# Mamba-2 layers and a quantised MLP on one core: decay products of two sequences in pairs on the two row halves of the array

## The chip, the core and the metric

The kernel runs on one core of a Trainium2 chip. The time is that of one execution on the device, in microseconds (us), and a kernel's time is the median of its runs. Engines are named as the profile names them: PE is TensorE, PEld its weight loads, DVE VectorE, ACT ScalarE, POOL GpSimd, SP the queue of transfers.

## What is computed

The input is x, 8 sequences of 1024 tokens with 256 values each. It is normalised, sent through two Mamba-2 layers (each with a residual), added to x, normalised again, and sent through three MLP blocks with quantised weights. The change touches the Mamba layers alone. Their core in the reference:

```python
zxbcdt = u @ in_w.T                      # z, xBC, dt
dt = softplus(dt + dt_bias)
xBC = silu(causal_conv1d(xBC) + conv_b)  # 4 taps per channel
dA = exp(dt * A)
state = dA_t * state + (dt_t * x_t) outer B_t
y_t = state . C_t                        # one step for each token
y = (y + D * xh) * silu(z)
y = y * rsqrt(mean(y * y) + EPS) * rms_w
return y @ out_w.T
```

The kernel computes the recurrence in chunks of 128 tokens. Inside a chunk, output i takes from input j the score (C_i . B_j) times the decay exp(cum_i - cum_j), where cum is the running sum of dt * A of one of the 8 heads. So each sequence and chunk needs 8 matrices of decays, 128x128 each: 1024 columns, two banks of 512.

## The kernel before

**Items and steps.** An item is one chunk of 4 sequences (b = 0 to 3): 8 chunks, 2 groups of 4 sequences, 2 layers, so 32 items. All engines walk the same list of items and meet only through semaphores. Each has a function `step(n, ...)` in which its order is written out by hand: the scan of item n is interleaved with the projections and the convolution of item n+1 and the start of item n+2. The Mamba part takes the first 1.8 ms of the program, the MLP the rest.

**The decay matrices.** The running sums are split in three bf16 parts and laid on partitions as `dstat` (stationary) and `dmov` (moving). A sequence uses 64 partitions: b even the partitions 0 to 63, b odd 64 to 127; `dmov[:, b // 2]` holds a pair of sequences, the first pair written by DVE (L1012), the second by POOL (L806). Decay product q of an item (`decays(n, q)`, L429) is one matmul 64 deep, 128 wide, 512 columns, for sequence b = q // 2 and heads 4 * (q % 2) to 4 * (q % 2) + 3. It goes to the bank `dbank[q % 2]`.

**What follows a product.** ACT takes the absolute value in the bank (L681), then exp of its negative (L683); DVE multiplies by the masked scores `gm` into `m` (L1055, function `weigh`). Product q may go out once `weigh` of q - 2 has read the bank, so the two banks alternate, and one product can be in ACT while the other is in DVE. All three engines take q in the order 0 to 7, each from its own place in its own step.

**Places.** PE issues q = 0 and 1 at the end of a step, behind the scores (L417); then come the transposes of item n+2 (L334) and the first half of the output product of item n (`result(n, 0)`, L512); q = 2; `square_sums` (L501); `project_dt` (L361); q = 3. In the next step: the first convolution tile's projection (`project_conv(n + 1, 0)`, L374), `turn_dt` (L368), q = 4, `turn_x` of sequence 0 (L442), the second half of the output product of the item before (`result(n - 1, 1)`, L512), q = 5, `project_conv` 1, `turn_x` 1 and 2, q = 6, `project_conv` 2, `turn_x` 3, `turn_b` (L448), q = 7, `carry` 0 and 1 (L462, two matmuls on each row half), `project_conv` 3, `carry` 2 and 3, `project_conv` 4, and then the outputs of the scan (L490, L494), 4 tiles of 16 small products, between them the projections for the gate.

**The chain through the engines there.** DVE's order is, in this stretch: `weigh` 3, moments of item n+2 (L145 and on), `scale_x` 0 (L1060, writes `dtx`), `weigh` 4, `convolve` 0 (L1039, L1041, L1043), `finish(n - 1, ..., 1)` (L1098, adds the product to `hres`), `scale_x` 1, `weigh` 5, `scale_x` 2, `convolve` 1, `scale_x` 3, `weigh` 6 and 7, `scale_c` 0 and 1 (L1065), `convolve` 2. PE's `turn_x` 1 writes `mix[0]`, which `finish` must have read. `carry` 0 needs `scale_x` 3; `project_conv` 4 needs `convolve` 2, which reads the same bank. ACT sits between: `raw_conv` (L643) moves a projection out of its bank for POOL's first tap (L836), `keep_b` (L688) copies B, `exp_carry` (L692) serves the carries. POOL has `to_end` (L845), its first taps and the decay of the state in one fixed order.

## Time and profile before

| | us |
|---|---|
| median of 3 runs | 2424.86 |
| the three runs | 2437.34, 2383.51, 2424.86 |
| the profiled execution, its own time | 2417.32 |
| its span, first to last instruction | 2415.5 |
| mean granted clock of TensorE in it | 0.906 |
| PE busy | 2113.9 (88%) |
| DVE busy | 1568.4 (65%) |
| ACT busy | 1266.1 (52%) |
| POOL busy | 935.1 (39%) |

The profile shows one execution. A busy time is the sum of what an engine's instructions take, and an idle stretch is put down to the instruction that ended it. The granted clock is the share of TensorE's full speed that the chip allowed: it has two levels, 1.00 (2.4 GHz) and 0.50 (1.2 GHz), and a value between them is a mean over a stretch. Matmuls overlap, so two of them stand for the time between the first one's start and the start of what comes next, not for the sum of their durations.

### The profile page before, as it was taken

The page shows a single profiled execution, that of the slowest core. Times are in us where ns is not written, and L with a number is a line of the kernel's source. Part 1 is how long each engine was busy: PE and PEld are TensorE (multiplying, and loading weights), DVE is VectorE, ACT ScalarE, POOL GpSimd, SP SyncE. Part 2 cuts the span into 40 slices and gives each one's busy share as a digit, 9 for nine tenths or more (in the row PEclk, how much of TensorE's full clock was granted, in tenths as well). Part 3 has the DMA queues.
Part 4 walks back from the last instruction along what each step waited for, and adds up shares of the span by engine and source line. Part 5 has one row for each costly group of instructions (what it writes and reads, how often), then busy time and mean ns, then how long its engine had stood idle before and what let it go on. Part 6 is the DMA issues. An engine that isn't in the chain of part 4 may idle for free. (4 is left out here: it accounts for less than half of the span.)

```text
span 2415.5 us, 37459 instructions
## 1 busy us (share of the span) xinstructions
PE 2113.9 (88%) x12544; PEld 1412.7 (58%) x12544; DVE 1568.4 (65%) x3503; ACT 1266.1 (52%) x2237; POOL 935.1 (39%) x840
## 2 busy tenths in 40 slices
PE   5899899999999998999898899999986688888887
PEld 4555555555555555565555555556553566766665
DVE  4666776566666655666656665666652688888886
ACT  3655565555555554566555665556641244444443
POOL 2455555445454543444444444444442111111110
PEclk8899999888898988999989998999996699999999
DMA  3011111000010011111101111001002111111110
GB/s 120 14 31 40 49 30 35 30 30 30 30 30 30 30 31 31 31 31 32 31 30 52 34 35 30 30 30 30 22 30 88 35 53 53 52 36 51 52 35 18
DMA packets 87250, 91.68 MB, mean 38 GB/s; under 512 B 4928, under 2 KB 82448, under 8 KB 87184
## 3 DMA queue, kind: packets, MB, share of 16 engines
q1 hardware_dynamic: 79360, 79.46, 10.1%
q10 hardware_dynamic: 7824, 11.37, 1.9%
q8 instruction: 38, 0.62, 0.1%
q14 instruction: 28, 0.23, 0.0%
HBM read 57.26 MB, written 25.17 MB: 34 GB/s over the span
## 5 line engine op out<-in xcount | busy, mean ns | idle before, releaser
L374 PE MATMUL L_front<-L_uhi,L_whi 128*128 128x512 f32 x576 | 275.9, 479 | 47.8 <-DVE L_xc L1043 47.5
L828 POOL TENSOR_TENSOR L_yg<-L_yg,L_sz 128x512 f32<-128x512 f32 x128 | 163.3, 1276 | 362.2 <-DVE L_yg L1070 362.2
L677 ACT ACTIVATE L_sz<-L_front,L_pbias 128x512 f32<-128x512 f32 x128 | 87.9, 687 | 356.8 <-PE L_front L374 356.8
L490 PE MATMUL L_ybank<-L_m,L_dtx 128*64 128x128 f32 x2048 | 257.1, 335 | 0.2 <-DVE L_yg L1070 0.2
L494 PE MATMUL L_ybank<-L_cs,L_state 64*64 64x128 f32 x2048 | 251.3, 327 | 0.0
L1555 POOL TENSOR_TENSOR M_rstd<-M_var,M_power 128x4 f32<-128x4 f32 x64 | 71.2, 1112 | 464.8 <-DVE M_var L156 464.8
L374 PE MATMUL L_front<-L_ulo,L_whi 128*128 128x512 f32 x576 | 245.9, 427 | 0.0
L374 PE MATMUL L_front<-L_uhi,L_wlo 128*128 128x512 f32 x576 | 245.6, 426 | 0.0
L836 POOL TENSOR_TENSOR L_xc<-L_xpad,L_vec 128x512 f32<-128x512 f32 x160 | 165.5, 1037 | 197.7 <-ACT L_xpad L643 197.3
L1055 DVE TENSOR_TENSOR L_m<-L_dbank,L_gm 128x512 f32<-128x512 f32 x256 | 172.3, 683 | 100.2 <-ACT L_dbank L683 100.2
L512 PE MATMUL L_mix<-L_wo,L_yg 128*128 128x256 f32 x1024 | 234.2, 382 | 0.8 <-DVE L_state L1078 0.8
L681 ACT ACTIVATE L_dbank<-L_dbank 128x512 f32<-128x512 f32 x256 | 149.3, 583 | 158.4 <-PE L_dbank L429 157.9
L1513 ACT ACTIVATE M_nrm<-M_lin,M_shift,M_rstd 128x256 f32<-128x256 f32 x192 | 92.7, 563 | 245.5 <-POOL M_shift L1563 245.5
L374 PEld LDWEIGHTS L_front<-L_uhi,L_whi 128*128 128x128 f32 x576 | 116.7, 203 | 158.9 <-DVE L_xc L1043 68.5
L845 POOL TENSOR_TENSOR L_wx<-L_dtx,L_decay 128x512 f32<-128x512 f32 x128 | 133.4, 1043 | 192.3 <-DVE L_dtx L1060 192.3
L512 PEld LDWEIGHTS L_mix<-L_wo,L_yg 128*128 128x128 f32 x1024 | 191.2, 192 | 25.5 <-issue 1.7
L490 PEld LDWEIGHTS L_ybank<-L_m,L_dtx 128*64 128x64 f32 x2048 | 113.8, 152 | 110.2 <-issue 106.0
L494 PEld LDWEIGHTS L_ybank<-L_cs,L_state 64*64 64x64 f32 x2048 | 110.4, 147 | 107.3 <-issue 107.3
L813 POOL TENSOR_TENSOR L_sq<-L_sq 128x512 f32<-128x512 f32 x96 | 123.6, 1288 | 111.9 <-ACT L_sq L696 107.8
L643 ACT ACTIVATE L_xpad<-L_front,L_pbias 128x512 f32<-128x512 f32 x160 | 109.8, 687 | 104.7 <-PE L_front L374 104.7
L683 ACT ACTIVATE L_dbank<-L_dbank 128x512 f32<-128x512 f32 x256 | 149.0, 582 | 8.1
L1039 DVE SCALAR_TENSOR_TENSOR L_front<-L_front,L_vec,L_xc 128x512 f32<-128x512 f32 x160 | 120.5, 753 | 33.7 <-POOL L_xc L836 33.7
(175 smaller groups left out, 4816.2 us busy)
## 6 DMA issues: line engine op xcount, KB each, us to landing
h<-L_hres SPq DMA_DIRECT2D x32, 512.0 KB, 3.0
L_hin<-in_x SPq DMA_DIRECT2D x16, 512.0 KB, 4.7
L_hres<-in_x SPq DMA_DIRECT2D x16, 512.0 KB, 3.9
L_cc<-L_xc ACTq DMA_DIRECT2D x64, 128.0 KB, 2.3
L_hin<-h SPq DMA_DIRECT2D x16, 512.0 KB, 4.7
L_hres<-h SPq DMA_DIRECT2D x16, 512.0 KB, 3.7
M_hin<-h SPq DMA_DIRECT2D x16, 512.0 KB, 3.8
M_xin<-in_x SPq DMA_DIRECT2D x16, 512.0 KB, 4.7
```

Source lines behind the costliest of these rows:

```text
L374: last = nc.tensor.matmul(to[:, :], ww[:, kd, tile * P:(tile + 1) * P], a[:, kd, :], start=i == 0, stop=i == len(passes) - 1)
L490: nc.tensor.matmul(to[half, at], dtx[:, b, 2 * t + odd, :], m[:, b, 2 * t + odd, :], start=True, stop=False, skip_group_check=True)
L494: last = nc.tensor.matmul(to[half, at], state[p][half, b, t, :], cs[half, b, t, :], start=False, stop=True, skip_group_check=True)
L512: last = nc.tensor.matmul(mix[1 - s][:, (b % 2) * DM:(b % 2 + 1) * DM], yg[:, t, b * P:(b + 1) * P], wo[layer][:, t, :], start=t == 0, sto ...
L681: nc.scalar.activation(dbank[q % 2][:, :], dbank[q % 2][:, :], ACT.Abs).then_inc(d_abs, 1)
L683: nc.scalar.activation(dbank[q % 2][:, :], dbank[q % 2][:, :], ACT.Exp, scale=-1.0).then_inc(d_exp, 1)
L813: nc.gpsimd.tensor_tensor(sq[:, 0, :], sq[:, 0, :], sq[:, t, :], ALU.add).then_inc(sq_added, 1)
L828: nc.gpsimd.tensor_tensor(yg[:, t, :], yg[:, t, :], sz[:, t, :], ALU.mult).then_inc(y_gated, 1)
L836: nc.gpsimd.tensor_tensor(xc[p][:, q, :].rearrange("p (b i) -> p b i", b=NB), xpad[:, q, :, 0:P], vector(layer, "conv_w", q * TAPS, 1).uns ...
L845: nc.gpsimd.tensor_tensor(wx[:, b, :, :], dtx[:, b, :, :], decay[p][:, b, :].unsqueeze(2).broadcast_to([P, NH, HD]), ALU.mult).then_inc(wx ...
L1039: nc.vector.scalar_tensor_tensor(acc, acc, weight(3), to, ALU.mult, ALU.add).then_inc(taps, 1)
L1055: nc.vector.tensor_tensor(m[:, b, 4 * half:4 * half + 4, :], dbank[half][:, :].rearrange("p (h i) -> p h i", i=P), gm[:, b, :].unsqueeze(1 ...
```

## The change

The four calls `decays(n, j)` of an item issue two matmuls each, one for each sequence of a pair: sequence 2 * (j // 2) on partitions 0 to 63 into `dbank[0]`, the next sequence on partitions 64 to 127 into `dbank[1]`, both for heads half j % 2. Product 2 * j + odd is now (sequence 2 * (j // 2) + odd, half j % 2), and DVE's `weigh` takes its sequence and half from that. The pair waits until both banks have been read (`m_done` at 8 * n + 2 * j). On PE the pair j = 1 stands where q = 3 stood (at the start of a layer ahead of `fold_bias`), j = 2 where q = 5 stood, j = 3 where q = 7 stood. On ACT, `exp_decay` 2 moves behind `keep_dt` of the next step, ahead of `exp_decay` 3; the rest of ACT's order and all of DVE's and POOL's stays.

```diff
--- before.py
+++ after.py
@@ -418,16 +418,18 @@
                                             cc[0:NS, b * P:(b + 1) * P], start=True, stop=True)
                 last.then_inc(g_done, 1)
 
-            def decays(n, q):
-                b, half = q // 2, q % 2
-                if q == 0:
+            def decays(n, j):
+
+                pair, half = j // 2, j % 2
+                if j == 0:
                     pe.wait_ge(dmov_done, n + 1)
-                elif q == 4:
+                elif j == 2:
                     pe.wait_ge(dmov2_done, n + 1)
-                wait(pe, m_done, 8 * n + q - 1)
-                rows = slice(ROWS * (b % 2), ROWS * (b % 2) + ROWS)
-                nc.tensor.matmul(dbank[half][:, :], dstat[rows, b // 2, :],
-                                 dmov[rows, b // 2, 4 * half:4 * half + 4, :], start=True, stop=True).then_inc(d_ready, 1)
+                wait(pe, m_done, 8 * n + 2 * j)
+                for odd in range(2):
+                    rows = slice(ROWS * odd, ROWS * odd + ROWS)
+                    nc.tensor.matmul(dbank[odd][:, :], dstat[rows, pair, :],
+                                     dmov[rows, pair, 4 * half:4 * half + 4, :], start=True, stop=True).then_inc(d_ready, 1)
 
             def turn_x(n, p, b):
 
@@ -529,35 +531,31 @@
                     project_z(n, t)
                 start_scan(n, p)
                 turn_u(n + 1, 1 - p)
-                decays(n, 2)
                 project_dt(n + 1)
-                decays(n, 3)
+                decays(n, 1)
 
             def start_scan(n, p):
                 scores(n, p)
                 decays(n, 0)
-                decays(n, 1)
 
             def step(n, layer, c, p):
                 more, more2 = follows(n, 1), follows(n, 2)
                 if more:
                     project_conv(n + 1, 0)
                     turn_dt(n + 1)
-                decays(n, 4)
                 turn_x(n, p, 0)
                 if follows_any(n):
                     result(n - 1, layer_of(n, layer, -1), 1)
-                decays(n, 5)
+                decays(n, 2)
                 if more:
                     project_conv(n + 1, 1)
                 turn_x(n, p, 1)
                 turn_x(n, p, 2)
-                decays(n, 6)
                 if more:
                     project_conv(n + 1, 2)
                 turn_x(n, p, 3)
                 turn_b(n, p)
-                decays(n, 7)
+                decays(n, 3)
                 carry(n, 0)
                 carry(n, 1)
                 if more:
@@ -587,15 +585,15 @@
                 if more2:
                     turn_u(n + 2, p)
                 result(n, layer, 0)
-                if more:
-                    decays(n + 1, 2)
                 square_sums(n)
+                if starts_layer(n + 2):
+                    decays(n + 1, 1)
                 if starts_layer(n + 2):
                     fold_bias(layer_of(n, layer, 2))
                 if more2:
                     project_dt(n + 2)
-                if more:
-                    decays(n + 1, 3)
+                if more and not starts_layer(n + 2):
+                    decays(n + 1, 1)
 
             front_part(0, 0)
             over_items(pe, step)
@@ -720,7 +718,6 @@
                 start_scan(n, p)
                 round_u(n + 1)
                 exp_decay(n, 1)
-                exp_decay(n, 2)
 
             def start_scan(n, p):
                 exp_sums(n, p)
@@ -730,6 +727,7 @@
                 more, next_layer = follows(n, 1), layer_of(n, layer, 1)
                 if more:
                     keep_dt(n + 1)
+                exp_decay(n, 2)
                 exp_decay(n, 3)
                 if more:
                     raw_conv(n + 1, next_layer, 1 - p, 0)
@@ -768,7 +766,6 @@
                     round_u(n + 2)
                 if more:
                     exp_decay(n + 1, 1)
-                    exp_decay(n + 1, 2)
                 if follows(n, 2):
                     if starts_layer(n + 2):
                         fold_weights(layer_of(n, layer, 2))
@@ -1048,11 +1045,11 @@
                                         tri[:, :].unsqueeze(1).broadcast_to([P, NB, P]), ALU.mult).then_inc(gm_done, 1)
 
             def weigh(n, q):
-                b, half = q // 2, q % 2
+                b, half, odd = 2 * (q // 4) + q % 2, q % 4 // 2, q % 2
                 dve.wait_ge(d_exp, 8 * n + q + 1)
                 if q == 0:
                     dve.wait_ge(gm_done, n + 1)
-                nc.vector.tensor_tensor(m[:, b, 4 * half:4 * half + 4, :], dbank[half][:, :].rearrange("p (h i) -> p h i", i=P),
+                nc.vector.tensor_tensor(m[:, b, 4 * half:4 * half + 4, :], dbank[odd][:, :].rearrange("p (h i) -> p h i", i=P),
                                         gm[:, b, :].unsqueeze(1).broadcast_to([P, NH // 2, P]), ALU.mult).then_inc(m_done, 1)
 
             def scale_x(n, p, b):
```

PE, from `turn_dt` to the second convolution tile's projection (the numbers behind `dbank`, `front` and `mix` are the bank's). Before:

```order
L368 MATMUL L_front0<-L_kept,L_dtT 128x128 x4
L97 REGISTER_ALU
L429 MATMUL L_dbank0<-L_dmov,L_dstat 128x512
L97 REGISTER_ALU
L442 MATMUL L_mix1<-L_kept,L_xc1 128x128 x4
L512 MATMUL L_mix0<-L_wo0,L_yg 128x256 x8
L97 REGISTER_ALU
L429 MATMUL L_dbank1<-L_dmov,L_dstat 128x512
L374 MATMUL L_front0<-L_uhi,L_whi 128x512
```

PE, the same place, now (the decay products stand on L431, `turn_x` on L444, the output product on L514):

```order
L368 MATMUL L_front0<-L_kept,L_dtT 128x128 x4
L97 REGISTER_ALU
L444 MATMUL L_mix1<-L_kept,L_xc1 128x128 x4
L514 MATMUL L_mix0<-L_wo0,L_yg 128x256 x8
L97 REGISTER_ALU
L431 MATMUL L_dbank0<-L_dmov,L_dstat 128x512
L431 MATMUL L_dbank1<-L_dmov,L_dstat 128x512
L374 MATMUL L_front0<-L_uhi,L_whi 128x512
```

Product 4 has moved from ahead of the 8 output products to behind them.

PE, from the second of the two `turn_x` to the product that feeds `carry`. Before:

```order
L442 MATMUL L_mix1<-L_kept,L_xc1 128x128 x4
L97 REGISTER_ALU
L429 MATMUL L_dbank0<-L_dmov,L_dstat 128x512
L385 ISA
L374 MATMUL L_front1<-L_uhi,L_whi 128x512
```

and behind the projection that begins there:

```order
L442 MATMUL L_mix0<-L_kept,L_xc1 128x128 x4
L446 REGISTER_ALU
L448 MATMUL L_mix1<-L_kept,L_xc1 128x128 x4
L97 REGISTER_ALU
L429 MATMUL L_dbank1<-L_dmov,L_dstat 128x512
```

PE, the end of that place, now (`turn_b` stands on L450, `carry` on L464):

```order
L444 MATMUL L_mix0<-L_kept,L_xc1 128x128 x4
L448 REGISTER_ALU
L450 MATMUL L_mix1<-L_kept,L_xc1 128x128 x4
L97 REGISTER_ALU
L431 MATMUL L_dbank0<-L_dmov,L_dstat 128x512
L431 MATMUL L_dbank1<-L_dmov,L_dstat 128x512
L456 REGISTER_ALU
L464 MATMUL L_mix0<-L_dmov,L_sel 128x512 x2
```

Product 6 has moved from ahead of the third convolution tile's projection to behind it, `turn_x` 3 and `turn_b`.

ACT, at that place, has in both kernels the same order; here as it now stands (L679 and L681 are abs and exp, L641 `raw_conv`, L686 `keep_b`):

```order
L679 ACTIVATE L_dbank0<-L_dbank0 128x512
L681 ACTIVATE L_dbank0<-L_dbank0 128x512
L635 REGISTER_ALU
L641 ACTIVATE L_xpad<-L_front1,L_pbias 128x4x128
L97 REGISTER_ALU
L686 ACTIVATE L_bt<-L_mix1 128x256
L678 REGISTER_ALU
L679 ACTIVATE L_dbank1<-L_dbank1 128x512
L681 ACTIVATE L_dbank1<-L_dbank1 128x512
```

Nothing moves on ACT here: product 6 is still taken ahead of `raw_conv` 2 and `keep_b`, product 7 behind them.

## Rows read from the trace of the kernel before

**Rows 1.** The page, part 1: busy time of each engine over the span.

```profile
PE 2113.9 (88%) x12544; PEld 1412.7 (58%) x12544; DVE 1568.4 (65%) x3503; ACT 1266.1 (52%) x2237; POOL 935.1 (39%) x840
```

**Rows 2.** Windows: the Mamba steps together, then three steps; the window, its length, busy times, PEclk.

```profile
59.50:1791.10 1731.60, 1578.23 (x9549) 991.74 (x9548) 1090.56 (x2169) 982.20 (x1736) 816.00 (x690) 0.91 0.10 32
1250.20:1303.10 52.90, 48.32 (x309) 30.92 (x308) 34.47 (x69) 31.52 (x56) 24.32 (x22) 0.97 0.12 35
1303.10:1357.00 53.90, 49.49 (x309) 31.36 (x308) 34.35 (x69) 31.71 (x56) 24.30 (x22) 0.94 0.11 34
1410.90:1471.80 60.90, 55.90 (x309) 34.16 (x308) 34.10 (x69) 31.62 (x56) 24.21 (x22) 0.83 0.10 30
```

**Rows 3.** Waits of PE over the span: engine, line, awaited; total us, times, longest.

```profile
PE L_mix L462 <- DVE L_dtx L1060: 71.5, 31, 2.3
PE L_front L374 <- DVE L_xc L1043: 47.5, 34, 4.5
PE L_mix L442 <- DVE L_hres L1098: 32.3, 30, 1.3
```

**Rows 4.** Timeline of PE in one step: start, us, tiles, count, idle before.

```profile
1304.11 0.59 PE L429 MATMUL L_dbank<-L_dmov,L_dstat 64*128 64x512 bf16 x2
1304.63 1.09 PE L334 MATMUL L_front<-L_kept,L_hin 128*128 128x128 f32 x8
...
1309.11 0.39 PE L429 MATMUL L_dbank<-L_dmov,L_dstat 64*128 64x512 bf16 x1
1309.43 1.05 PE L501 MATMUL L_ybank<-L_ones,L_sq 128*128 128x1 f32 x8
1310.34 0.40 PE L361 MATMUL L_front<-L_uhi,L_whi 128*8 128x512 f32 x1
...
1318.53 0.39 PE L429 MATMUL L_dbank<-L_dmov,L_dstat 64*128 64x512 bf16 x1
...
1321.53 1.09 PE L442 MATMUL L_mix<-L_kept,L_xc 128*128 128x128 f32 x8 [1.03 <-DVE L_hres L1098]
...
1328.06 0.61 PE L462 MATMUL L_mix<-L_dmov,L_sel 64*128 64x512 bf16 x4 [2.34 <-DVE L_dtx L1060]
1328.60 0.50 PE L374 MATMUL L_front<-L_uhi,L_whi 128*128 128x512 f32 x1
...
1332.90 0.80 PE L374 MATMUL L_front<-L_uhi,L_whi 128*128 128x512 f32 x1 [1.04 <-DVE L_xc L1043]
```

**Rows 5.** Timeline of ACT in the same step.

```profile
1314.59 0.58 ACT L681 ACTIVATE L_dbank<-L_dbank 128x512 f32<-128x512 f32 x1
1315.20 0.58 ACT L683 ACTIVATE L_dbank<-L_dbank 128x512 f32<-128x512 f32 x1
...
1318.95 0.58 ACT L681 ACTIVATE L_dbank<-L_dbank 128x512 f32<-128x512 f32 x1 [3.17 <-PE L_dbank L429]
...
1325.52 0.38 ACT L688 ACTIVATE L_bt<-L_mix 128x256 f32<-128x256 f32 x1 [0.27 <-PE L_mix L448]
1325.80 0.59 ACT L681 ACTIVATE L_dbank<-L_dbank 128x512 f32<-128x512 f32 x1
```

**Rows 6.** Timeline of DVE in the same step.

```profile
1308.67 1.29 DVE L961 TENSOR_TENSOR L_ulo<-L_front,L_uhi 128x512 fp32r<-128x512 f32 x2
...
1317.76 0.68 DVE L1055 TENSOR_TENSOR L_m<-L_dbank,L_gm 128x512 f32<-128x512 f32 x1
...
1320.60 0.87 DVE L1098 SCALAR_TENSOR_TENSOR L_hres<-L_mix,L_rrms,L_hres 128x256 f32<-128x256 f32 x2
...
1327.92 1.28 DVE L1055 TENSOR_TENSOR L_m<-L_dbank,L_gm 128x512 f32<-128x512 f32 x2
```

**Rows 7.** Windows just ahead of a fall of the clock, and the low stretch behind another.

```profile
1326.00:1329.40 3.40, 1.34 (x7) 0.79 (x8) 3.25 (x6) 1.68 (x4) 2.35 (x4) 1.00 0.91 301
1329.40:1336.20 6.80, 5.76 (x18) 2.91 (x16) 5.78 (x11) 4.34 (x9) 2.62 (x2) 0.50 0.00 0
1442.00:1462.50 20.50, 20.50 (x117) 10.69 (x116) 7.63 (x17) 5.80 (x10) 3.58 (x3) 0.50 0.06 13
```

## The prediction

> **What bounds the kernel now.** I read the page's busy times first, then windows by step, the waits of PE, and last the timelines of PE, ACT and DVE side by side in one step at full clock. PE is busy 88% of the span [rows 1], and in the 31 steps that prepare a next item 1578.2 of 1731.6 us [rows 2], so PE is the engine to relieve. But it is not always the one that ends last. Three waits stand in each step, all in the stretch between the first convolution tiles and the scan's outputs: for `hres`, for `dtx` and for `xc`, all on DVE [rows 3]. In the step at 1303 they are 1.03, 2.34 and 1.04 us [rows 4]. There the chain DVE -> PE -> DVE -> POOL -> DVE sets the pace, and whatever delays DVE ahead of the first wait arrives at the outputs in full; whatever PE saves ahead of it only makes the wait longer. From the outputs to the end of the step PE is busy without a gap worth naming, and the change touches nothing there. So the place to look at is small: is DVE earlier or later at `finish` (L1098), `scale_x` 3 and `convolve` 2?
>
> The second thing that the windows show is the clock. A step takes 52.9 us with a mean granted clock of 0.97, 53.9 with 0.94, 60.9 with 0.83 [rows 2]. Seven of the 31 steps are of the third kind (the first begins at 380, the last at 1410.9), and the layer change is long too. The clock fell at 1329.4 behind a stretch in which PE was busy 1.34 of 3.4 us, the wait for `dtx` [rows 7], and came back 6.8 us later. Where it falls just ahead of the outputs it stays at half for 20.5 us [rows 7], and that makes a 60.9 step. The idle time of PE before the outputs thus has a second price.
>
> **The change, part by part.** All times at full clock, in the step at 1304.11.
>
> *The pairs on PE.* Two products on the same rows took 1304.63 - 1304.11 = 0.52 us, a single one 1309.43 - 1309.11 = 0.32 [rows 4]. How two on different rows go is shown by `carry`: four such matmuls, two on each half, took 1328.60 - 1328.06 = 0.54 [rows 4], no more than two on one half. So I take 0.32 for a pair; the other end is 0.52. An item's products cost 0.52 + 6 x 0.32 = 2.44 before and 4 x 0.32 = 1.28 now: 1.16 us less, which over 31 steps would be 36 us if all of it counted.
>
> *What of it counts.* Up to the pair j = 2 PE saves 0.20 (first pair), 0.32 (q = 2) and 0.32 (q = 4), and q = 3 has become a pair at the same price. `project_dt` needs `ulo`, which DVE ends at 1308.67 + 1.29 = 1309.96 [rows 6], some 0.1 more until PE sees it; PE would be there at 1310.34 - 0.52 = 1309.82, so it gives back about 0.2. The pair j = 2 starts at 1318.53 - 0.62 = 1317.91. The other end, nothing given back, is 0.2 less.
>
> *Product 4 is late.* It used to be issued ahead of the eight output products, and ACT took it at 1314.59 [rows 5], 3.2 us before DVE wanted it at 1317.76 [rows 6]. Now it goes out behind them. From issue to ACT's start lie 1318.95 - 1318.53 = 0.42 [rows 4, 5], abs and exp take 2 x 0.61 (1314.59 to 1315.20 is one) [rows 5]. So DVE's `weigh` 4 can start at 1317.91 + 0.42 + 1.22 = 1319.55 and a little, instead of 1317.76: 1.8 us later. DVE takes its work in order, so `convolve` 0 and `finish` are 1.8 later too (1320.60 becomes 1322.4) [rows 6], and behind `finish` waits PE's `turn_x` 1: 1321.53 becomes 1323.3, and its wait grows from 1.03 to some 3.5 us [rows 4]. Queued behind `turn_x` 1 are `project_conv` 2, `turn_b` and the pair j = 3.
>
> *Product 6 is late.* ACT still takes it ahead of `raw_conv` 2, `keep_b` and product 7. It now comes behind `turn_b`. From `turn_x` 1 to ACT's start on the product behind `turn_b` were 1325.80 - 1321.53 = 4.27 us, of which 0.32 was product 6 itself and about 0.06 `keep_b` [rows 4, 5], so ACT begins product 6 at 1323.3 + 3.9 = 1327.2, ends it at 1328.4, then moves the projection (about 0.6, the same form as abs), B (0.28, from 1325.52 to 1325.80) [rows 5], and product 7 until 1330.6. DVE's `weigh` 6 and 7 began at 1327.92 and took 1.28 [rows 6]; the last ended at 1329.2, and would now end at 1331.3: 2.1 later. `scale_c`, `convolve` 2 and with it `project_conv` 4 follow (1332.90 [rows 4] becomes about 1334.9). The scale_x path by itself gives 1.8, so the step grows by 1.8 to 2.1; I take 1.9.
>
> *Products 2 and 3.* ACT takes 2 behind `keep_dt`, later by about 2 us, and DVE waits for it where it had it at hand; `weigh` 3 comes out within 0.2 of its place, since DVE waited there for `turn_dt` before. It is covered by `scale_x` 0 being ahead of the late product 4 anyway; bare it costs 0.2, inside the range. The wait for both banks costs nothing by itself: `weigh` 3 is done at about 1315.2, the pair j = 2 goes at 1317.9. At the layer's start, once, the bias waits for product 2: about 1 us.
>
> The sum at an unchanged clock: 31 x 1.9 = 59, bounds 31 x 1.6 = 50 and 31 x 2.3 = 71.
>
> *The clock.* PE's idle time ahead of the outputs grows from 4.4 us to 8 or more, in three or four pieces, and the new piece of 3.5 is longer than any of the others. I expect one more low stretch in most steps. Its price is read from the two short kinds of step: 53.9 - 52.9 = 1.0 us [rows 2]. So 31 x 1.0 = 31. Bounds: 0, and 31 x 2.9 = 90, when all of the work between the new wait and the pair j = 3 (2.9 us and more) runs at half clock and product 6 is later by as much. For the 60.9 steps I take the same number, as the last wait ahead of the outputs stays as long as it was.
>
> Sum: 2417.3 (the profiled execution, 1.8 of it around the span) + 59 + 31 = 2507. The median of the runs shown is 7.5 above that execution and the lowest 34 below it, so I stay with 2507.
>
> *A rule against the change.* The row says that a pair costs ACT four instructions, 2.4 us, and DVE two, and that these stand in the chain [rows 5, 6]. The Trainium skill says the same in general: a faster array does not empty its banks faster, and the copying out of PSUM may become the bottleneck ("TensorEngine Tiling (Array Packing)", PSUM Bottleneck). By that rule the 36 us of the array are not to be had here and the time does not fall; by the busy share of PE alone it would fall to 2381. The trace so far is with the rule.
>
> **The rivals.**
> 1. *Clock as before.* Only the chain grows: 2417 + 59 = 2476. For it: the falls were one for each step already, and a new one may only take the place of an old one. Against it: the new gap.
> 2. *The clock stays low through the whole stretch.* The clock is low from the new wait to the outputs, 2.9 us more in each step, and some six more steps go the way of the 60.9: 2417 + 59 + 90 + 6 x 7 = 2608. For it: 13 us in which PE would be idle for more than half. The Trainium skill tells of kernels whose every burst starts cold behind a wait ("TensorE: Matmul & The Clock Gate", HAM oscillation). That rule's case is this rival; the fall at 1329.4 [rows 7] agrees with it, the quick return in most steps does not.
> 3. *The long falls vanish (not slower).* The new gap of 3.5 us draws the fall to an earlier place, from which the clock is back before the outputs start. Then no step is of the 60.9 kind: 7 x 7.5 = 52 and about 8 at the layer change are won, against 59 lost: 2417. It decides if the clock is at full when the outputs start in all steps. For it: falls that came early were short. Against it: the wait for `xc` ahead of the last projection is still there.
> 4. *Packing pays.* If DVE were not late, PE would give 1.16 us per step: 2381. It needs product 4 through ACT before `scale_x` 0 ends; the rows leave 1.8 us missing.
> 5. *The halves do not run together.* A pair costs 0.52. Then three pairs ahead of product 4 give 0.2 each and DVE is 0.6 later: 2507 + 31 x 0.6 = 2526. Against it: the carries.
>
> **Chances.** Forecast 0.50, rival 1 0.18, rival 2 0.12, rival 3 0.11, rival 4 0.03, rival 5 0.06. The likeliest one's own range is 2475 to 2545. For 8 in 10 I go down to half of rival 3, 2446, and up to the lower part of rival 2, 2590. A measurement of this kernel tells about 2% from no change, 48 us, so the bounds are 2376 and 2473. Faster: 0.03, nearly all rival 4. Same: rival 3 and a quarter of rival 1 and a little, 0.17. Slower: 0.80.
>
> **What would show it.** Right: PE's wait for `hres` ahead of `turn_x` 1 at about 3.5 us in every step; DVE with a new wait for ACT ahead of `weigh` 4; ACT's `raw_conv` 2 some 4 us later in the step; the two matmuls of a pair starting within a few hundredths of a us; short steps of 55 to 56 us; DVE, ACT and POOL with unchanged busy times. Wrong: a wait for `hres` as short as before, a mean clock in the Mamba steps well above 0.91 (rival 3) or below 0.85 (rival 2), or the second matmul of a pair starting 0.2 us behind the first (rival 5).

## The result, and the profile after

The changed kernel takes 2495.07 us (median of 10 runs, 2478.67 to 2506.86), the kernel before 2402.08 us in the same measurement (10 runs, 2383.51 to 2437.34). The ratio is 1.0407, 95% interval 1.0365 to 1.0448: 4% slower, 93 us by the medians. (A ratio leaves out the runs of a kernel that lie over 1.5% above its fastest, here three of the ten of before, so it is a little above 2495.07 / 2402.08 = 1.039.) The profiled execution took 2485.96 us with a span of 2484.2, 68.6 us more than the one of before.

The page's parts 1 and 2 of the changed kernel (busy times over the span, then PE and its granted clock in 40 slices) answer to [rows 1]:

```profile
PE 2113.7 (85%) x12544; PEld 1438.9 (58%) x12544; DVE 1562.1 (63%) x3503; ACT 1254.6 (51%) x2237; POOL 933.9 (38%) x840
...
PE   5888888888888888888888888888887588888887
...
PEclk8989899998999898999899998989997599999999
```

PE is as busy as before, in microseconds, with 1.16 us less work in each item. A busy time measured at half clock is longer, and the 31 steps now have 341 us of half clock instead of 297; that hides a part of the saving, and where the rest of it went in this sum was not looked into. DVE, ACT and POOL have their old work.

Windows of the changed kernel (window, length, busy times, PEclk, DMA share, GB/s): the 31 steps together, a short step, a long one, and two pieces of the short one. They answer to [rows 2] and [rows 7].

```profile
59.70:1859.10 1799.40, 1578.72 (x9550) 1018.91 (x9549) 1083.82 (x2169) 970.93 (x1736) 815.93 (x690) 0.91 0.10 31
1285.30:1340.60 55.30, 48.17 (x309) 31.39 (x308) 34.62 (x69) 31.39 (x56) 24.18 (x22) 0.97 0.11 33
520.80:584.80 64.00, 56.87 (x310) 35.40 (x309) 34.52 (x71) 31.40 (x56) 29.01 (x25) 0.81 0.10 29
1302.40:1305.80 3.40, 0.48 (x4) 0.48 (x5) 2.80 (x5) 0.81 (x2) 0.20 (x1) 1.00 0.00 0
1305.80:1309.20 3.40, 3.40 (x12) 2.77 (x11) 2.16 (x4) 0.00 (x0) 2.35 (x3) 0.50 0.46 154
```

The steps went from 1731.6 [rows 2] to 1799.4 us, which is all of the 68 us. A short step now takes 55.4 us, where the short ones of before took 52.9; 7 of the 31 take 64.0 (the long ones took 60.9 to 61.2 before, also 7), and 5 take 56.7. The last two rows are new: PE was busy for 0.48 of 3.4 us ahead of 1305.8, the clock fell there, and the next 3.4 us ran at half.

The waits of the changed kernel (engine, line, awaited; total us, times, longest) answer to [rows 3]:

```profile
ACT L_dbank L679 <- PE L_dbank L431: 331.5, 65, 8.6
DVE L_m L1052 <- ACT L_dbank L681: 252.4, 188, 12.2
PE L_mix L444 <- DVE L_hres L1095: 107.2, 32, 3.5
PE L_front L374 <- DVE L_xc L1040: 49.1, 34, 4.5
PE L_mix L464 <- DVE L_dtx L1057: 44.0, 31, 2.8
```

The wait for `hres` has grown from 32.3 to 107.2 us, 2.4 us a step. Its source stands in the line above it: DVE waits 188 times for a product out of ACT, in 252 us. The same row before:

```profile
DVE L_m L1055 <- ACT L_dbank L683: 100.2, 35, 3.9
```

Nearly all of those 100 us are ahead of `weigh` 0, in both kernels. Of the 152 new ones 48 are ahead of `weigh` 4, the ones that count here, 52 ahead of `weigh` 2 and 37 ahead of `weigh` 7. The wait for `dtx` is shorter because PE comes to it later, after work at half clock; where the clock is kept up it is 2.85 us long (the kernel with the gap filled, below).

The timeline of PE in the short step at 1285.3 (start, us, tiles, count, idle before) answers to [rows 4]:

```profile
1286.57 1.10 PE L334 MATMUL L_front<-L_kept,L_hin 128*128 128x128 f32 x8
...
1292.17 0.40 PE L361 MATMUL L_front<-L_uhi,L_whi 128*8 128x512 f32 x1 [0.26 <-DVE L_ulo L958]
...
1293.66 0.39 PE L431 MATMUL L_dbank<-L_dmov,L_dstat 64*128 64x512 bf16 x2
1293.97 0.50 PE L374 MATMUL L_front<-L_uhi,L_whi 128*128 128x512 f32 x1
...
1299.90 0.39 PE L431 MATMUL L_dbank<-L_dmov,L_dstat 64*128 64x512 bf16 x2
...
1305.32 1.57 PE L444 MATMUL L_mix<-L_kept,L_xc 128*128 128x128 f32 x8 [3.45 <-DVE L_hres L1095]
...
1310.20 0.39 PE L431 MATMUL L_dbank<-L_dmov,L_dstat 64*128 64x512 bf16 x2
1311.92 0.60 PE L464 MATMUL L_mix<-L_dmov,L_sel 64*128 64x512 bf16 x2 [1.32 <-DVE L_dtx L1057]
...
1318.00 0.50 PE L374 MATMUL L_front<-L_uhi,L_whi 128*128 128x512 f32 x1 [1.63 <-DVE L_xc L1040]
```

A step begins with its first score product: at 1285.27 here, and at 1303.11, 1.00 us ahead of the first group of [rows 4], before. A pair of decay products lasts 0.39 us in all and the next thing starts 0.31 us behind its start, so the halves do run together (in the pairs j = 1 to 3 the second matmul starts 0.003 us behind the first; the first pair is told of at the end). Counted from the step's start, `turn_x` 1 comes at 20.05 (18.42 before), and the last projection ahead of the outputs at 32.73 (29.79 before).

ACT and DVE in the same step answer to [rows 5] and [rows 6]. ACT:

```profile
1300.32 0.58 ACT L679 ACTIVATE L_dbank<-L_dbank 128x512 f32<-128x512 f32 x1 [3.07 <-PE L_dbank L431]
...
1310.63 0.58 ACT L679 ACTIVATE L_dbank<-L_dbank 128x512 f32<-128x512 f32 x1 [7.41 <-PE L_dbank L431]
...
1311.73 0.68 ACT L641 ACTIVATE L_xpad<-L_front,L_pbias 128x512 f32<-128x512 f32 x1
```

DVE:

```profile
1301.55 0.69 DVE L1052 TENSOR_TENSOR L_m<-L_dbank,L_gm 128x512 f32<-128x512 f32 x1 [1.48 <-ACT L_dbank L681]
...
1304.40 0.87 DVE L1095 SCALAR_TENSOR_TENSOR L_hres<-L_mix,L_rrms,L_hres 128x256 f32<-128x256 f32 x2
...
1313.82 0.69 DVE L1052 TENSOR_TENSOR L_m<-L_dbank,L_gm 128x512 f32<-128x512 f32 x1 [1.27 <-ACT L_dbank L681]
```

Product 4 reaches ACT at 15.05 of the step (11.48 before), DVE waits 1.48 us for it, and `weigh` 4 starts at 16.28 instead of 14.65. ACT then sits idle for 7.41 us until product 6 is there, and `weigh` 7 waits again.

### The profile page after: what moved, and what is told of

It reads as the page before. It is cut to its first block and busy times, and to the rows that moved or that the text cites. A ratio compares the mean times of both kernels' runs of the same rounds, so it can differ in the third digit from the quotient of the medians.

```text
span 2484.2 us, 37387 instructions
## 1 busy us (share of the span) xinstructions
PE 2113.7 (85%) x12544; PEld 1438.9 (58%) x12544; DVE 1562.1 (63%) x3503; ACT 1254.6 (51%) x2237; POOL 933.9 (38%) x840
## 5 line engine op out<-in xcount | busy, mean ns | idle before, releaser
L374 PE MATMUL L_front<-L_uhi,L_whi 128*128 128x512 f32 x576 | 283.0, 491 | 49.5 <-DVE L_xc L1040 49.1
L679 ACT ACTIVATE L_dbank<-L_dbank 128x512 f32<-128x512 f32 x256 | 149.7, 585 | 331.5 <-PE L_dbank L431 331.5
L374 PE MATMUL L_front<-L_ulo,L_whi 128*128 128x512 f32 x576 | 254.1, 441 | 0.0
L374 PE MATMUL L_front<-L_uhi,L_wlo 128*128 128x512 f32 x576 | 253.5, 440 | 0.0
L514 PE MATMUL L_mix<-L_wo,L_yg 128*128 128x256 f32 x1024 | 231.9, 379 | 0.8 <-DVE L_state L1075 0.8
L374 PEld LDWEIGHTS L_front<-L_uhi,L_whi 128*128 128x128 f32 x576 | 121.8, 211 | 150.3 <-DVE L_xc L1040 69.3
L514 PEld LDWEIGHTS L_mix<-L_wo,L_yg 128*128 128x128 f32 x1024 | 189.6, 190 | 24.7 <-issue 1.6
L444 PE MATMUL L_mix<-L_kept,L_xc 128*128 128x128 f32 x512 | 92.4, 326 | 107.6 <-DVE L_hres L1095 107.2
L1036 DVE SCALAR_TENSOR_TENSOR L_front<-L_front,L_vec,L_xc 128x512 f32<-128x512 f32 x160 | 120.5, 753 | 54.1 <-POOL L_xc L833 54.1
L681 ACT ACTIVATE L_dbank<-L_dbank 128x512 f32<-128x512 f32 x256 | 149.0, 582 | 8.1
```

The lines of the kernel that those rows point to most:

```text
L374: last = nc.tensor.matmul(to[:, :], ww[:, kd, tile * P:(tile + 1) * P], a[:, kd, :], start=i == 0, stop=i == len(passes) - 1)
L514: last = nc.tensor.matmul(mix[1 - s][:, (b % 2) * DM:(b % 2 + 1) * DM], yg[:, t, b * P:(b + 1) * P], wo[layer][:, t, :], start=t == 0, sto ...
L679: nc.scalar.activation(dbank[q % 2][:, :], dbank[q % 2][:, :], ACT.Abs).then_inc(d_abs, 1)
L681: nc.scalar.activation(dbank[q % 2][:, :], dbank[q % 2][:, :], ACT.Exp, scale=-1.0).then_inc(d_exp, 1)
L1036: nc.vector.scalar_tensor_tensor(acc, acc, weight(3), to, ALU.mult, ALU.add).then_inc(taps, 1)
```

## The experiments

The theories at the start. A: product 4 reaches DVE 1.6 us late, since it goes out behind the output products, and DVE's chain hands that on. D: the longer gap brings on a fall of the clock, and falls cost as much again. Rivals: B, the pairs themselves (both banks waited for together) cost the time; C, product 6 does; E, the two row halves or the new numbering cost something. One more came up on the way, F: with the clock out of the way, the 1.16 us saved on PE in each item show in the time. All twelve kernels compute the whole output, and each is set against the kernel before on the same chip. A step is the distance from one item's first score product to the next item's; "short step" is the shortest kind that recurs in the kernel's profile, and a "long" one has the clock at half from just ahead of the outputs on. Between the two lie steps that are 1 to 3 us above the short one, with another or a longer fall; in the kernel before, its three unfilled variants and the two unfilled ones with product 4 early they are as frequent as the short ones or more so (about 54 us, 55.8 and 57.2 where product 4 is late). So the table also has the 31 steps of the profiled execution together; the kernel before has a short step of 52.9, 7 long ones, and 1731.6 us.

| kernel | median us | ratio to before (95%) | short step | long steps in its profile | 31 steps, us |
|---|---|---|---|---|---|
| changed | 2495.07 | 1.041 (1.037 to 1.045) | 55.4 | 7 | 1799.4 |
| before, product 4 late | 2416.62 | 1.009 (1.006 to 1.013) | 54.4 | 0 | 1731.5 |
| before, product 6 late | 2371.40 | 0.990 (0.987 to 0.994) | 52.9 | 0 | 1693.4 |
| before, new numbering | 2375.90 | 0.992 (0.988 to 0.995) | 52.7 | 3 | 1693.5 |
| changed, hres gap filled | 2392.71 | 1.000 (0.997 to 1.004) | 54.1 | 0 | 1706.7 |
| changed, product 4 early | 2374.32 | 0.993 (0.990 to 0.996) | 52.9 | 0 | 1686.5 |
| changed, ACT's product 6 behind | 2403.93 | 1.004 (1.000 to 1.007) | 54.6 | 1 | 1720.5 |
| changed, both edits | 2378.24 | 0.993 (0.990 to 0.996) | 52.9 | 0 | 1689.9 |
| before, gaps filled | 2319.85 | 0.968 (0.963 to 0.973) | 52.4 | 0 | 1641.9 |
| changed, xc gap filled | 2422.65 | 1.011 (1.007 to 1.015) | 55.2 | 0 | 1745.6 |
| changed, all gaps filled | 2369.13 | 0.989 (0.985 to 0.992) | 54.1 | 0 | 1694.9 |
| changed, product 4 early, gaps filled | 2324.27 | 0.969 (0.965 to 0.974) | 52.4 | 0 | 1647.7 |
| the same, DVE's finish ahead of convolve 0 | 2322.61 | 0.968 (0.964 to 0.972) | 52.5 | 0 | 1647.7 |

(Short and long steps are counted without the step at the layer's change.)

**Product 4 late, alone.** In the kernel before:

```diff
-                decays(n, 4)
                 turn_x(n, p, 0)
                 if follows_any(n):
                     result(n - 1, layer_of(n, layer, -1), 1)
+                decays(n, 4)
                 decays(n, 5)
```

> The kernel before with one step of PE moved: product 4 goes out behind the eight output products, next to product 5, nothing paired and nothing else changed. Theory A (product 4 reaches DVE late): PE's wait for hres ahead of turn_x 1 grows from 1.03 to about 3.0 us and the step by 1.6 to 1.7 us; a low stretch of the clock behind that wait adds up to 1 us; ratio to before 1.02 to 1.035. Rival B (the loss comes of the pairs, both banks waited for together): nothing is paired here, so 1.00 within 0.005.

The timeline of PE in this kernel, at `turn_x` 1:

```profile
1256.38 1.41 PE L442 MATMUL L_mix<-L_kept,L_xc 128*128 128x128 f32 x8 [3.23 <-DVE L_hres L1098]
```

The wait is there without any pair, with 3.23 us, the clock falls behind it in every step, and the short step is 1.5 us longer than before (54.4 against 52.9). `turn_x` 1 starts 1.93 us late here (20.37 of the step against 18.44, medians), since PE has saved nothing ahead of it. The ratio, 1.009, is below what was expected: the profile has no long step, where that of before has 7, and its 31 steps take as long as those of before (1731.5 and 1731.6 us). So the mechanism of A stands without the pairs. The ratio alone would hardly tell it from B's 1.00; the wait and the step do.

**Product 6 late, alone.** In the kernel before:

```diff
                 turn_x(n, p, 2)
-                decays(n, 6)
...
                 turn_b(n, p)
+                decays(n, 6)
                 decays(n, 7)
```

> The kernel before with product 6 issued behind turn_b, next to product 7; nothing else changed. Theory A: ACT takes product 6 ahead of raw_conv 2 and keep_b, so weigh 7 ends later; with turn_x 1 in its old place and a clock at full there, product 6 reaches ACT at 21.9 us of the step instead of 19.9, weigh 7 ends 0.3 to 0.6 us later, ratio 1.005 to 1.012. Rival B: 1.00. Rival C (product 6 alone carries most of the loss): 1.02 and more.

None of the three: 0.990. `turn_x` 1, `carry` 0 and `weigh` 7 stand within 0.02 us of their old places in the step (`weigh` 7 ends at 26.11, 26.10 before, medians over the steps), so a late product 6 costs nothing at full clock, and A's 0.3 to 0.6 us are a miss. The 0.01 gained lies in the falls again: its profile has no long step.

**The numbering alone.** In the kernel before, on PE and likewise in DVE's `weigh`, with all places and waits as they were:

```diff
-                b, half = q // 2, q % 2
+                b, half, odd = 2 * (q // 4) + q % 2, q % 4 // 2, q % 2
...
-                nc.tensor.matmul(dbank[half][:, :], dstat[rows, b // 2, :],
+                nc.tensor.matmul(dbank[odd][:, :], dstat[rows, b // 2, :],
```

> The kernel before with every product at its old place and under its old wait, but with the numbering of the pairs (product 2j of the even sequence, 2j + 1 of the odd one, each on its own rows and bank). Only products 0 and 1 stand next to each other, so only they can run together. Theory A: that pair takes 0.32 instead of 0.52 us, and the 0.2 us end in the wait for ulo or hres: ratio 0.995 to 1.002. Rival E (products on different rows do not start together, or the other mapping costs DVE or the banks something): the pair stays at 0.52, or the ratio is above 1.005.

The step is 0.2 us shorter up to `turn_x` 1 (18.26 against 18.47, medians over the steps), as A has it, and E falls. 31 times 0.2 is 6 us; the ratio of 0.992 lies a little below A's range, and the rest of it goes with three long steps in place of seven in the profile.

**The gap filled.** In the changed kernel, between `project_conv` 1 and `turn_x` 1:

```diff
+            def fill():
+                for _ in range(14):
+                    nc.tensor.matmul(ybank[1][:, 0:512], identb[:, :], mask[:, 0:4, :], start=True, stop=True)
...
                     project_conv(n + 1, 1)
+                fill()
                 turn_x(n, p, 1)
```

> The changed kernel with 14 matmuls without use (bf16, 512 columns, identity by mask, into a bank that nobody reads then, about 3.0 us) in the 3.45 us gap ahead of turn_x 1. They add no wait that counts, since the gap is longer. Theory D (the fall of the clock behind that gap is a part of the loss): the clock is at full in turn_x 1, project_conv 2 and turn_b, these take 3.5 instead of 4.9 us, the short step falls from 55.4 to about 54.4, ratio to before 1.02 to 1.03 instead of 1.041. Rival: the clock falls all the same, or the chain through ACT and DVE does not see those 1.4 us; then 1.04.

The timeline of PE in this kernel, a short step:

```profile
1290.28 3.19 PE L436 MATMUL L_ybank<-L_mask,L_identb 128*128 128x512 bf16 x14
1293.88 1.09 PE L448 MATMUL L_mix<-L_kept,L_xc 128*128 128x128 f32 x8 [0.41 <-DVE L_hres L1100]
...
1297.18 0.39 PE L431 MATMUL L_dbank<-L_dmov,L_dstat 64*128 64x512 bf16 x2
1300.42 0.61 PE L468 MATMUL L_mix<-L_dmov,L_sel 64*128 64x512 bf16 x4 [2.85 <-DVE L_dtx L1062]
```

From `turn_x` 1 to the pair behind `turn_b` lie 3.30 us instead of 4.88 (1305.32 to 1310.20 above). The short step falls by 1.3 us to 54.1, and no long step is left in the profile: 14 idle products in each step take 4% off the time. D holds, and its share is larger than was expected (1.02 to 1.03).

**Product 4 early, and ACT's order.** In the changed kernel, the pair j = 2 ahead of the output products, where it waits for `weigh` 3:

```diff
                 turn_x(n, p, 0)
+                decays(n, 2)
                 if follows_any(n):
                     result(n - 1, layer_of(n, layer, -1), 1)
-                decays(n, 2)
```

> The changed kernel with the pair j = 2 issued between turn_x 0 and the eight output products, where it must wait for weigh 3. Theory A: PE waits about 0.9 us there, product 4 is through ACT before scale_x 0 ends, weigh 4 is back at 14.7 us of the step (16.3 in the changed kernel), the wait for hres is about 1 us, the clock does not fall behind it, the projection ahead of the outputs starts at 29.8 to 30.1 (32.7 in the changed kernel), and the ratio to before is 0.99 to 1.005, although all products still go in pairs and both banks are still waited for together. Rival B (the pairs and their common wait cost the time): 1.02 or more.

The timeline of PE in this kernel:

```profile
1219.67 0.39 PE L431 MATMUL L_dbank<-L_dmov,L_dstat 64*128 64x512 bf16 x2 [0.81 <-DVE L_m L1052]
...
1226.10 1.09 PE L444 MATMUL L_mix<-L_kept,L_xc 128*128 128x128 f32 x8 [1.00 <-DVE L_hres L1095]
...
1229.40 0.39 PE L431 MATMUL L_dbank<-L_dmov,L_dstat 64*128 64x512 bf16 x2
1232.63 0.61 PE L464 MATMUL L_mix<-L_dmov,L_sel 64*128 64x512 bf16 x4 [2.85 <-DVE L_dtx L1057]
```

All as A has it: the common wait costs PE 0.81 us, at a place where PE is ahead, the wait for `hres` is back at 1.00, the projection ahead of the outputs at 29.8 to 30.0 of the step (30.2 to 30.4 where the clock falls in the wait for `dtx`), the short step at 52.9, the ratio at 0.993. One line on PE takes the whole loss away, and with it B. The second edit moves ACT's product 6 behind `raw_conv` 2 and `keep_b`:

```diff
-                exp_decay(n, 6)
                 if more:
                     raw_conv(n + 1, next_layer, 1 - p, 2)
                 keep_b(n)
+                exp_decay(n, 6)
                 exp_decay(n, 7)
```

> The changed kernel with ACT's products 6 and 7 behind raw_conv 2 and keep_b. Product 4 is as late as in the changed kernel, so the clock falls behind the wait for hres as there. Theory A: product 7 leaves ACT about 0.9 us earlier, weigh 7 ends at 28.4 to 28.5 instead of 29.25, the last projection starts at 31.9 to 32.0 instead of 32.74, the short step is 54.6 instead of 55.4, ratio 1.02 to 1.035. Rival (the order in ACT costs nothing, only the half clock does): 55.4 and 1.04.

The short step is 54.6, exactly where A put it, `weigh` 7 ends at 28.44 and the last projection starts at 31.93, so while product 6 is delayed by the half clock its place in ACT costs 0.8 us. The ratio is 1.004 and not 1.02 to 1.035: only one long step is left in the profile, which nobody had expected.

> The changed kernel with both edits: pair j = 2 ahead of the output products, ACT's product 6 behind raw_conv 2 and keep_b. Theory A: like the first edit alone, within 0.003, since at full clock product 6 isn't what ends last; ratio 0.985 to 1.005. Rival C (product 6 costs something of its own at full clock): 0.01 below the first edit alone.

0.993, as the first edit alone: at full clock ACT's order costs nothing, and C falls.

**The clock and the chain taken apart.** In the kernel before, 10 idle products ahead of `carry` 0 and 5 ahead of `project_conv` 4:

```diff
                 decays(n, 7)
+                fill(10)
                 carry(n, 0)
...
                 carry(n, 3)
+                fill(5)
                 if more:
                     project_conv(n + 1, 4)
```

> The kernel before with 10 matmuls without use in its wait for dtx (2.3 us) and 5 in the wait for xc ahead of the last projection, in the manner of the filled kernel. Theory D (the falls of the clock are made by the gaps and are a large part of the time): no fall in the loop's steps, or few, no step of 61 us, short step 51.3 to 52, ratio 0.96 to 0.975. Rival: the clock falls once in each step whatever the gaps; then 1.00.

The ratio is 0.968, as D has it, and the clock falls in no step but the first and the one at the layer's change. The short step is 52.4 and not 51.3 to 52, so the fall in a short step of before had cost 0.5 us, less than was thought.

Then the changed kernel with its last gap alone filled (6 products ahead of `project_conv` 4), and with all three filled (14, 12 and 6):

> The changed kernel with 6 matmuls without use in the last of its gaps alone, the 1.63 us ahead of the last projection before the outputs. The fall at 20 to 21 us of the step, behind the wait for hres, stays. Theory D: the 64 us steps are made by a fall that this last gap brings on; they go (7 in the changed kernel's profile, 8.6 us each, 60 us), the short steps stay at 55.4; ratio 1.015 to 1.025. Rival: the long falls come of the earlier gaps; then as many 64 us steps as before and 1.04.

> The changed kernel with matmuls without use in all three gaps: 14 ahead of turn_x 1, 12 ahead of carry 0, 6 ahead of the last projection. Theory A and D together: no falls in the loop's steps, so what is left is the chain through product 4 alone: 1.65 us a step more than the filled kernel before (52.4), that is 54.0 to 54.1 in every step; ratio 0.985 to 0.995, and 0.02 to 0.023 above the filled kernel before (0.968).

A step of the kernel before with filled gaps, its windows as above:

```profile
1229.80:1282.20 52.40, 50.84 (x325) 31.60 (x324) 34.27 (x69) 31.62 (x56) 24.26 (x22) 1.00 0.11 35
```

A step of the changed kernel with all gaps filled:

```profile
1266.50:1320.60 54.10, 52.81 (x340) 32.99 (x341) 34.41 (x69) 31.30 (x56) 24.33 (x22) 1.00 0.11 34
```

In both the clock falls in the first step and in the one at the layer's change and in no other. What is left between them, 54.07 against 52.42 us, is the chain alone: 1.65 us a step, 51 us in 31, 0.020 of the ratio. The 31 steps together, before with filled gaps and changed with filled gaps:

```profile
58.60:1700.50 1641.90, 1581.74 (x10014) 983.41 (x10013) 1100.63 (x2169) 982.01 (x1736) 815.96 (x690) 0.99 0.11 34
58.50:1753.30 1694.80, 1642.32 (x10479) 1025.65 (x10540) 1106.30 (x2169) 971.52 (x1736) 815.94 (x690) 0.99 0.11 33
```

By these rows the chain makes 52.9 us. Filling takes 89.7 us off the steps of before (1731.6 [rows 2]) and 104.6 off those of the changed kernel (1799.4), so of the 67.8 us between the two profiled executions the clock has 14.9.

Filling the last gap alone shortens it from 1.63 to 0.24 us:

```profile
1334.34 0.50 PE L374 MATMUL L_front<-L_uhi,L_whi 128*128 128x512 f32 x1 [0.24 <-DVE L_xc L1045]
```

All seven long steps go, the short ones stay at 55.2 to 55.4, and there are nine steps of 56.7 instead of five; the ratio, 1.011, lies a little below the range expected. So the long steps of the changed kernel need that last gap. The gap alone does not make them: with product 4 late alone it is 1.64 us in every step behind the first, and no step is long; with the `hres` gap filled they go too.

**Does the saving on PE show when the clock is out of the way?** The changed kernel with product 4 early and 12 and 5 idle products, then the same with DVE's `finish` ahead of `convolve` 0:

> The changed kernel with pair j = 2 ahead of the output products, 12 matmuls without use ahead of carry 0 and 5 ahead of the last projection. Theory A: the pairs save PE 1.16 us a step, but DVE's chain ends last, so it is no faster than the filled kernel before: steps of 52.4 to 52.5, ratio 0.965 to 0.972. Rival F (what PE saves shows once the clock no longer falls): 51.3, ratio 0.955.

```diff
+                if follows_any(n):
+                    finish(n - 1, layer_of(n, layer, -1), None, 1 - p, 1)
                 if more:
                     convolve(n + 1, layer1, 1 - p, 0)
-                if follows_any(n):
-                    finish(n - 1, layer_of(n, layer, -1), None, 1 - p, 1)
                 scale_x(n, p, 1)
```

> The same with DVE's finish(n - 1, 1) ahead of convolve 0, so that turn_x 1 needn't wait for the convolution. Theory A: the wait for hres goes, scale_x 1 can start some 0.35 us earlier, and that passes on to the outputs: steps of 52.0 to 52.2, ratio 0.960 to 0.967. Rival: project_conv 2, which needs convolve 0, is later by as much and takes it back; then as the run before it.

It doesn't show: 0.969 against 0.968 of the kernel before with filled gaps, the same step of 52.4. F falls. The swap gains nothing either, against A's 0.960 to 0.967: the wait for `hres` goes and `turn_x` 1 starts at 17.33 of the step instead of 18.49, but `carry` 0 stays where it was (25.00 and 25.02, medians). The timeline of DVE in it:

```profile
1197.16 0.88 DVE L1101 SCALAR_TENSOR_TENSOR L_hres<-L_mix,L_rrms,L_hres 128x256 f32<-128x256 f32 x2 [0.73 <-PE L_mix L518]
```

The 0.75 us for which DVE had waited ahead of `scale_x` 1 are now spent ahead of `finish`, for the output product. The fastest kernels of the study are thus the three with filled gaps in which product 4 goes out ahead of the output products, 3.1% to 3.2% under the kernel before, and what makes them so is not the pairing.

## Why the prediction came out as it did, step by step

**The halves run together.** As predicted: 0.31 us for a pair, 0.32 was taken.

**Product 4 late, 1.8 us.** Measured 1.63 at `weigh` 4 and 1.63 at `turn_x` 1, and the wait for `hres` at 3.45 us for a predicted 3.5. The sum had the pair go out at 14.80 us of the step (1317.91), 0.62 us earlier than product 5 did before; it went out at 14.63 (1299.90), 0.79 us earlier, and that is the difference. From there ACT starts 0.42 us later, as read.

**Product 6 late, up to 2.1 in all at full clock, 1.9 taken.** Missed in size. Without falls of the clock `weigh` 7 ends 1.63 us late (27.73 against 26.10) where 2.1 were reckoned, and the last projection is 1.65 us late, no more than `turn_x` 1 itself: product 6 costs nothing of its own there. With the fall it does, since the pair behind `turn_b` comes at 24.95 of the step instead of 23.36. The term of 31 x 1.9 = 59 measured 51 by the short steps, 53 by the 31 steps together and 48 by the ratios (0.9885 - 0.9683).

**Products 2 and 3, and the wait for both banks.** No cost, as reckoned: with product 4 early they stand as in the changed kernel, and the short step is the 52.9 of before.

**The clock, 31 us.** The mechanism was right: a fall stands behind the new gap in every step but the first, and the 31 steps have 61 falls instead of 34. Its price of 1.0 us a step was not. It was the difference of two kinds of step, 53.9 and 52.9, and both have a fall; against the 52.4 us of the kernel before with filled gaps they cost 1.5 and 0.5. Against its own filled kernel (54.1) a changed step of 55.4 pays 1.3, because the fall also delays product 6 on its way through ACT (with ACT's product 6 behind, the same fall costs 0.5), and one of 56.7 pays 2.6. In 17 of the 31 steps the old short fall is gone or costs nothing, so the new one in part takes its place, which is what rival 1 had for its reason. In the two profiled executions the clock adds 14.9 us in all, half of what was forecast. By the ratios over all runs it adds more: the clock costs the changed kernel 0.052 (1.0407 - 0.9885) and the kernel before 0.032 (1 - 0.9683), 0.0205 more, 49 us. The profiled execution of before is 15 us above its median and that of the changed kernel 9 us below its own, which is most of the difference. The intervals of the ratios are 0.004 to 0.005 to each side, so 48 is good to some 15 us and 49 to some 18.

**The sum.** 59 + 31 = 90 were forecast on top of 2417.3. Between the profiled executions it was 53 + 15 = 68, and the profiled execution took 2486: both terms were too large. By the ratios it was 48 + 49 = 97, beside 93 by the medians (the two parts add up to the ratio by the way they are made): there the first term was too large and the second too small. That 2507 lies only 12 us from the median of 2495 is in part luck: it rested on the profiled execution of before, which lies 15 us above the median of its 10 runs, and took over whatever falls that execution happened to have.

**The long steps.** Predicted as many as before. In the two profiled executions it is 7 and 7. Over the runs it isn't alike: the kernel before has mean clocks from 0.929 down to 0.896 in times from 2381 to 2438, the changed one 0.902 to 0.890 in times from 2479 to 2507. The two profiles differ by 69 us, the medians by 93; that the rest lies in the number of long steps fits the clocks, but was not seen step by step, since only one execution of each has a trace.

**The rivals.** Clock as before (2476) and clock low throughout (2608) are both wrong: a fall was added in nearly every step, and it left after 3.4 us. The first is less far off than its number says: 2417 and the chain's 53 make 2470, and the profiled execution was 2486. That the long falls vanish was the rival on the other side, and three kernels show that they can (product 4 late alone, the hres gap filled, the xc gap filled), but the changed kernel kept them. That packing pays (2381) is wrong too: PE's saving shows neither in the changed kernel nor, with product 4 early and filled gaps, in the step of 52.4 us. And the halves do run together (the other case was put at 2526). The rule of the Trainium skill on emptying the banks ("TensorEngine Tiling (Array Packing)", PSUM Bottleneck) holds here: ACT's and DVE's passes over the banks stand in the chain, and with the pairs and without falls the step is the same 52.4 us as without pairs. What the rule has to be read with is the order: with product 4 early the pairs cost nothing, so it was not the width of the passes that made the kernel slower but the place of one product.

## What to carry to other kernels

Before work is packed on an engine that is busy 88% of the time, look which wait ends last in the stretch where the work stands: PE here gave up 1.16 us in each item and got none of it back, and moving one product of the pair behind 3.5 us of other matmuls, so that two could go together, made DVE 1.65 us late in every item. When products are paired, move the later one forward and pay the wait where the engine is ahead (0.81 us here, at no cost in time), not the earlier one back. And count a gap on TensorE twice: as time, and as a possible fall of the clock, which in the steps of the changed kernel costs 105 us, more than the chain's 53, though most of it was there before the change; idle products in the gaps show in one run how much.

## What the runs showed that had not been expected

- Idle products in the gaps took 3.2% off the kernel before (2319.85 against some 2396 us) and 4% to 5% off the changed one, with more work on PE and none on the other engines. The granted clock over the 31 steps is 0.99 in the kernels with all their gaps filled, and 1.00 in the single steps shown.
- Where the clock falls decides its price. In the changed kernel 3.4 us at half clock behind `turn_x` 1 cost 1.3 us, and a second fall of 3.4 us at 33.4 us of the step another 1.3; a fall just ahead of the outputs, at 34.0 us of the step, lasts 20.5 us and costs 8.6. A second short fall at 28 us of the step cost nothing: steps with it and without it both take 55.4 us, as PE waits there anyway.
- Small shifts decide whether the long falls come at all. The changed kernel with ACT's order alone edited is 0.8 us shorter in each step and has 1 long step instead of 7 in its profile, so its time fell by 91 us in the medians where 25 were to be had from the 0.8 us.
- Two matmuls on different halves need not start in the order in which they were issued: below, a decay product starts ahead of two of the scores that were issued before it. The scores use the partitions 0 to 63 only; in the changed kernel and in the one with the new numbering the second product of the first pair, on the other half, runs beside the last scores, and the first follows 0.33 us later. The timeline of PE in the kernel with the new numbering:

```profile
1206.31 0.39 PE L429 MATMUL L_dbank<-L_dmov,L_dstat 64*128 64x512 bf16 x1
1206.41 0.38 PE L417 MATMUL L_ybank<-L_cc,L_xc 64*128 64x128 f32 x2
1206.64 0.38 PE L429 MATMUL L_dbank<-L_dmov,L_dstat 64*128 64x512 bf16 x1
```

  By name the trace doesn't tell the two apart; that the earlier one is the second is concluded from the half that the scores leave free. If it is so, a semaphore that counts the two does not tell which of them has ended; here nothing hangs on that, as ACT takes the first bank 2.7 us after both have started (1288.98 and 1286.26 in the changed kernel).
